# Expert stage of a Perceiver block: token and gate scattered to slots, four sets of expert weights, residual summed per expert and scattered to the output

### What does this kernel compute?

```python
T, E, C = 2048, 8, 256
xt = layernorm(x).reshape(T, 256)
probs = softmax(xt @ Wg);  eidx = argmax(probs);  gate = probs[eidx]
pos = number of earlier tokens of the same expert
keep = pos < C;  flat = where(keep, eidx * C + pos, E * C)   # beyond C: dropped
xd = zeros(E * C, 256).at[flat].set(xt)                      # slots of each expert
h = silu(xd @ W1) * (xd @ W3)                                # per expert, 352 hidden
out = (h @ W2)[flat] * gate * keep
x = x + out + (silu(xt @ sw1) * (xt @ sw3)) @ sw2            # the shared expert too
```

### Which lines change?

While tokens are routed, each token's number and its gate are kept in a small tile (`tag`). During the last tile they are scattered to slots as pairs of two words (`tag_rows`, the memory of the former `expert_out`), sixteen indirect transfers, and read back by slot (`tags`). Weights get four buffers instead of two; all eight blocks of rows are loaded at once after the last scatter. Per expert, POOL gathers the base rows of its slots' tokens from `out` (`rest`), VectorE adds gate times result, and POOL scatters the sums to `out`; empty slots carry a token number out of bounds. The store to `expert_out` and the closing pass are gone. The expert loops are unrolled.

```diff
 # tokens
+V.tensor_copy(tag[:, bass.ds(p.tile * 2, 1)].bitcast(U32), token[:])
+V.tensor_scalar(token[:], token[:], float(P), None, ALU.add)
-V.tensor_scalar(keep[:], pos[:], float(CAP), None, ALU.is_lt)
-V.tensor_tensor(slots[:, bass.ds(p.tile, 1)], flat[:], keep[:], ALU.mult)
-step(V.reciprocal(gate_[:], esum[:]))
-V.tensor_tensor(gates[:, bass.ds(p.tile, 1)], gate_[:], keep[:], ALU.mult)
+V.reciprocal(tag[:, bass.ds(p.tile * 2 + 1, 1)], esum[:])
+V.tensor_tensor(slots[:, bass.ds(p.tile, 1)], flat[:], lmax[:], ALU.add)
...
 # GpSimd
+def put_tags(n):
+    pool.indirect_dma_start(tag_rows, bass.IndirectOffsetOnAxis(ap=slots[:, n:n + 1], axis=0), tag[:, 2 * n:2 * n + 2], None,
+                            bounds_check=E * CAP - 1, oob_is_err=False).then_inc(tagged, 16)
+def last_norm(p):
+    rsqrt(p, "ln1", 0)
+    if p.kind == "last":
+        pool.wait_ge(slot_ready.sem, slot_ready.before(p))
+        pool.wait_ge(tagged, 16)
+        gate()
+        for n in range(TILES - 1):
+            put_tags(n)
+def last_rows(p):
+    scatter(p)
+    if p.kind == "last":
+        put_tags(TILES - 1)
...
-for n in range(TILES):
-    pool.indirect_dma_start(got[n], None, oe_rows, bass.IndirectOffsetOnAxis(ap=slots[:, n:n + 1], axis=0))
+def gather_rest(e):
+    for a in range(2):
+        pool.indirect_dma_start(rest[2 * e + a], None, d["out"], token_of(e, a), bounds_check=TOKENS - 1,
+                                oob_is_err=False).then_inc(gathered[e], 16)
+def put_sums(e):
+    for a in range(2):
+        pool.wait_ge(added.sem, added.at(Period("expert", e), f"a{a}"))
+        pool.indirect_dma_start(d["out"], token_of(e, a), eo[e % 4][:, a], None, bounds_check=TOKENS - 1,
+                                oob_is_err=False).then_inc(put[e % 4], 16)
+pool.wait_ge(base_out.sem, base_out.at(LAST, "o"))
+pool.wait_ge(tags_in[0], 16)
+for e in range(2):
+    gather_rest(e)
+pool.wait_ge(tags_in[1], 16)
+for e in range(2, 3):
+    gather_rest(e)
+for e in range(E):
+    if e + 3 < E:
+        gather_rest(e + 3)
+    put_sums(e)
...
 # SyncE
+for e in range(4):
+    load_up(e)
+sp.wait_ge(filled["3"].sem, filled["3"].at(p, "K7"))
+for e in range(2):
+    load_down(e)
+sp.wait_ge(filled["5"].sem, filled["5"].at(p, "rk3"))
+for e in range(2, 4):
+    load_down(e)
 store_base(p)
 store_base(LAST)
 sp.wait_ge(scattered.sem, scattered.at(LAST, "scat"))
+for e in range(E):
+    sp.dma_start(xrows[e], xd_rows[e * CAP:(e + 1) * CAP, :].rearrange("(p a) c -> p a c", p=P)).then_inc(rows_in[e], 16)
+for e in range(4, E):
+    q = Period("expert", e - 4)
+    sp.wait_ge(filled["2"].sem, filled["2"].at(q, "h"))
+    load_up(e)
+    sp.wait_ge(filled["D"].sem, filled["D"].at(q, "dn"))
+    load_down(e)
...
 # TensorE
+for e in range(E):
+    if e + 1 < E:
+        expert_up(Period("expert", e + 1), e + 1)
+    if e + 2 < E:
+        expert_turn(Period("expert", e + 2), e + 2)
+    expert_down(Period("expert", e), e)
...
 # ScalarE
+act.wait_ge(tagged, 16 * (TILES + 1))
+for k, (e0, e1) in enumerate(TAG_PARTS):
+    act.dma_start(tags[:, e0:e1], tag_rows[CAP * e0:CAP * e1].rearrange("(e p a) c -> p e (a c)", p=P, a=2))
+expert_turn(Period("expert", 0))
+for e in range(E):
+    expert_exp(Period("expert", e), e)
+    if e + 1 < E:
+        expert_turn(Period("expert", e + 1))
...
 # VectorE
+def expert_sums(p, e):
+    dve.wait_ge(tags_in[0 if e < 2 else 1], 16)
+    dve.wait_ge(gathered[e], 2 * 16)
+    if e >= 4:
+        dve.wait_ge(put[e % 4], 2 * 16)
+    dve.wait_ge(filled["D"].sem, filled["D"].at(p, "dn"))
+    for a in range(2):
+        V.scalar_tensor_tensor(eo[e % 4][:, a], Db[:, DIM * a:DIM * (a + 1)], tags[:, e, 2 * a + 1:2 * a + 2],
+                               rest[2 * e + a], ALU.mult, ALU.add).then_inc(added.sem, 1)
+    dve.wait_ge(added.sem, added.at(p, "a1"))
+    V.memset(junk[:], 0.0).then_inc(drained["D"].sem, 1)
+for e in range(E):
+    expert_hidden(Period("expert", e), e)
+    if e:
+        expert_sums(Period("expert", e - 1), e - 1)
+expert_sums(Period("expert", E - 1), E - 1)
```

More of the change, by code:

```diff
@@ L57 @@
 N_CONST = sum(CONSTS.values())
-DVE_STEPS = dict(pro=54, full=53, last=29, expert=0)
-POOL_STEPS = dict(pro=37, full=40, last=5, expert=0)
+DVE_STEPS = dict(pro=56, full=52, last=28, expert=0)
+POOL_STEPS = dict(pro=37, full=40, last=6, expert=0)
 class Period:
@@ L70, in __init__ @@
         self.early = 0 if kind == "pro" else i + 1
-KINDS = (("pro", 1), ("full", TILES - 1), ("last", 1), ("expert", E // 2))
+KINDS = (("pro", 1), ("full", TILES - 1), ("last", 1), ("expert", E))
 PRO = Period("pro")
@@ L188, in slot_events @@
     names = {p.kind: [s for s in steps_of("PE", p) if slot in SLOTS[s]] for p in (PRO, FULL, LAST)}
-    names["expert"] = {"0": ["h0", "h1"], "1": [], "2": ["h0", "h1"], "3": [], "4": [], "5": [], "D": ["dn0", "dn1"], "E": ["xt0", "xt1"]}[slot]
+    names["expert"] = {"0": ["h"], "1": [], "2": ["h"], "3": [], "4": [], "5": [], "D": ["dn"], "E": ["xt"]}[slot]
     return Events(sem, **names)
@@ L310, in build @@
         pos = sb("pos", [P, 1])
-        keep = sb("keep", [P, 1])
         flat = sb("flat", [P, 1])
-        gate_ = sb("gate_", [P, 1])
         slot_s = sb("slot_s", [P, 1], U32)
+        tag = sb("tag", [P, 2 * TILES])
         slots = sb("slots", [P, TILES], U32)
-        gates = sb("gates", [P, TILES])
+        token = sb("token", [P, 1])
+        tags = sb("tags", [P, E, 4])
         sig = sb("sig", [P, FC, P])
@@ L415, in build @@
         slot_ready = Events(sem("slot_ready"), full=["h"], last=["h"])
-        sig_ready = Events(sem("sig_ready"), full=["h"], last=["h"], expert=["h0", "h1"])
-        sig_exp = Events(sem("sig_exp"), full=["e", "l"], last=["e", "l"], expert=["e0", "l0", "e1", "l1"])
+        sig_ready = Events(sem("sig_ready"), full=["h"], last=["h"], expert=["h"])
+        sig_exp = Events(sem("sig_exp"), full=["e", "l"], last=["e", "l"], expert=["e", "l"])
         scattered = Events(sem("scattered"), 16, pro=["zeros"], full=["scat"], last=["scat"])
+        tagged = sem("tagged")
+        tags_in = [sem(f"tags_in{k}") for k in range(2)]
+        TAG_PARTS = ((0, 2), (2, E))
         start_dve = Events(sem("start_dve"),
                            pro=["ones"] + steps_among("DVE", PRO, ["low", "wk", "wt", "gg", "wql", "W0l", "W1l"]))
[L422 to L429, removed]
+        rows_in = [sem(f"rows_in{e}") for e in range(E)]
+        up_in = [sem(f"up_in{e}") for e in range(E)]
+        down_in = [sem(f"down_in{e}") for e in range(E)]
+        gathered = [sem(f"gathered{e}") for e in range(E)]
+        added = Events(sem("added"), expert=["a0", "a1"])
+        put = [sem(f"put{k}") for k in range(4)]
         sc_open = sem("sc_open")
@@ L441, in build @@
         LATE_LOADS = ((wg[:], d["wg"]), (sw13[:], d["sw13"]), (sw2[:], d["sw2"]))
-        xd_rows, oe_rows = d["xd"], d["oe"]
+        xd_rows, tag_rows = d["xd"], d["oe"].rearrange("n (a c) -> (n a) c", c=2)
         block = ctx.enter_context(nc.Block())
         spare = [w[:, :, :].rearrange("p k n -> p (k n)").bitcast(F32) for w in (wq_hi, wq_lo, wqk_hi, wqk_lo)]
-        ew13 = [x[:, 0:KC * 2 * FC * P].rearrange("p (k w f) -> p k w f", k=KC, w=2) for x in spare[0:2]]
-        ew2 = [x[:, 0:FC * DIM].rearrange("p (f n) -> p f n", f=FC) for x in spare[2:4]]
@@ L449, in build @@
-        xd = [ctxn[:, 2 * k:2 * k + 2].rearrange("p a k n -> p a (k n)") for k in range(2)]
-        xdT = rkb[:, 0].rearrange("p g n -> p (g n)")[:, 0:KC * CAP].rearrange("p (k n) -> p k n", k=KC)
-        esig = [x[:, FC * DIM:FC * (DIM + CAP)].rearrange("p (f n) -> p f n", f=FC) for x in spare[2:4]]
-        ehT = [pT_words[k][:, 0:FC * CAP].rearrange("p (f n) -> p f n", f=FC) for k in range(2)]
-        eo = [flat_view(oT[:, 4 * k:4 * k + 4], "p a n", 2) for k in range(2)]
-        fin = [x[:, :].rearrange("p b n -> p (b n)").rearrange("p (a c) -> p a c", c=DIM) for x in
-               (qpT, rkx[:].rearrange("p a k n -> p (a k) n"))]
@@ L456, in build @@
-        fin = [f[:, 4 * k:4 * k + 4] for f in fin for k in range(2)]
-        got = [pxT[:, 2 * n:2 * n + 2, :].rearrange("p a n -> p (a n)") for n in range(8)]
-        got += [px[:, 2 * n:2 * n + 2, :].rearrange("p a n -> p (a n)") for n in range(8)]
+        ew13 = [x[:, 0:KC * 2 * FC * P].rearrange("p (k w f) -> p k w f", k=KC, w=2) for x in spare]
+        rkx_words = rkx[:].rearrange("p a k n -> p (a k n)")
+        ew2 = [w[:].bitcast(F32)[:, 0:FC * DIM] for w in (wk_hi, wk_lo)] + [rkx_words[:, FC * DIM * k:FC * DIM * (k + 1)] for k in range(2)]
@@ new lines, in build @@
+        ew2 = [w.rearrange("p (f n) -> p f n", f=FC) for w in ew2]
+        row_homes = [rkb[:].rearrange("p a g n -> p (a g n)"), qpT[:].rearrange("p b n -> p (b n)")]
+        row_homes = [x[:, 2 * DIM * k:2 * DIM * (k + 1)] for x in row_homes for k in range(4)]
+        xrows = [x.rearrange("p (a c) -> p a c", c=DIM) for x in row_homes]
+        prob_words = prob[:].rearrange("p b g s -> p (b g s)")
```

(143 more changed lines are left out.)

### What did one profiled run look like?

One profiled execution on the slowest core, in us unless ns is written; L12 is line 12 of the kernel. 1 busy time (PEld: TensorE's weight loads), 2 busy tenths in 40 slices (PEclk: granted clock), 3 DMA queues, 4 the chain that ended last, 5 costly groups with the idle time before them and its releaser, 6 DMA issues.

```text
span 1457.0 us, 34962 instructions
## 1 busy us (share of the span) xinstructions
PE 1274.8 (87%) x10526; PEld 856.9 (59%) x10526; DVE 916.5 (63%) x3300; ACT 892.3 (61%) x3736; POOL 541.9 (37%) x1337
## 2 busy tenths in 40 slices
PE   5777999999999999999999999999999999846781
PEld 2554666666666666666656566666666666535661
DVE  6744767677676767676767676767666776631212
ACT  4455676767675757585767677676767676611330
POOL 2044252626262534344353525252526262400004
PEclk9998999999999999999999999999999999956986
DMA  9100000101010101010000000000101011003434
GB/s 372 42 23 12 21 23 11 33 11 34 11 33 11 34 11 33 7 34 11 26 18 23 22 17 28 16 22 15 29 11 33 11 33 69 6 1 106 142 112 130
DMA packets 41183, 59.58 MB, mean 41 GB/s; under 512 B 5094, under 2 KB 35953, under 8 KB 40096
## 3 DMA queue, kind: packets, MB, share of 16 engines
q1 hardware_dynamic: 36880, 50.73, 10.9%
q0 software_dynamic: 2064, 6.14, 1.3%
q10 hardware_dynamic: 2176, 2.10, 0.4%
HBM read 48.62 MB, written 10.49 MB: 41 GB/s over the span
## 4 chain that ended last, share of the span: by engine, by line
PE 51%; DVE 16%; issue 8%; ACT 8%; POOL 5%; DMA 3%; POOLq 0%; SPq 0%; DVEq 0%; ACTq 0%
PE AB L603 25%; PE Db L603 9%; PE Eb L603 7%; DVE kst L1345 3%; PE C L603 3%; DVE rq L1402 2%; DMA ctxn<-expert_rows 2%; PE C L728 2%; PE C L743 2%; POOL prob L1202 2%; ACT AB L961 1%; ACT prob L1031 1%; DVE pT L1529 1%; DVE px L1611 1%; ACT wt_q L953 1%
## 5 line engine op out<-in xcount | busy, mean ns | idle before, releaser
L961 ACT ACTIVATE AB<-AB 128x128 f32<-128x128 f32 (+1 forms) x1160 | 304.9, 263 | 108.2 <-PE AB L603 105.1
L1157 POOL TENSOR_TENSOR pjunk<-pjunk 128x1 f32<-128x1 f32 x288 | 57.1, 198 | 681.4 <-DVE sinv L1524 387.0
L1345 DVE BATCH_NORM_STATS2 kst<-AB 128x6 f32<-128x256 f32 x512 | 181.7, 417 | 110.1 <-PE AB L603 110.1
L603 PE MATMUL AB<-wk_hi,c_hi 128*128 128x512 f16 x512 | 199.7, 390 | 21.8 <-POOL c_lo L1163 10.0
L961 ACT ACTIVATION_READ_ACCUMULATOR AB<-AB 128x1 f32 (+1 forms) x1160 | 218.1, 188 | 0.0
L603 PE MATMUL AB<-wk_lo,c_hi 128*128 128x512 f16 x512 | 197.8, 386 | 0.0
L603 PE MATMUL AB<-wk_hi,c_lo 128*128 128x512 f16 x512 | 197.3, 385 | 0.0
L1031 ACT ACTIVATE prob<-prob,nbias,rq 128x257 f32<-128x257 f32 x256 | 150.7, 593 | 8.0 <-DVE nbias L1519 8.0
L1202 POOL TENSOR_SCALAR prob<-prob,sinv 128x257 f32<-128x257 f32 x256 | 129.9, 507 | 20.2
L603 PE MATMUL AB<-ctxT,qpT 128*128 128x257 f32 x512 | 123.2, 383 | 11.4 <-ACT pxT L1063 11.4
L603 PEld LDWEIGHTS AB<-wk_hi,c_hi 128*128 128x128 f16 x512 | 50.9, 99 | 103.7 <-issue 32.5
(11 more groups left out here) (270 smaller groups left out, 2853.7 us busy)
## 6 DMA issues: line engine op xcount, KB each, us to landing
ctxT<-in_ctxT SPq DMA_DIRECT2D x64, 128.5 KB, 2.1
ctxn<-in_ctxn SPq DMA_DIRECT2D x64, 128.0 KB, 2.1
wq_hi<-in_w SPq DMA_DIRECT2D x4, 768.0 KB, 5.0
wq_lo<-in_w SPq DMA_DIRECT2D x4, 768.0 KB, 6.6
expert_rows<-base POOLq DMA_DIRECT2D x1, 2048.0 KB, 15.6
xin<-in_x SPq DMA_DIRECT2D x16, 128.0 KB, 2.2
prob<-in_wqT SPq DMA_DIRECT2D x1, 2048.0 KB, 19.3
xres<-in_x SPq DMA_DIRECT2D x16, 128.0 KB, 2.0
```

Of the source, the lines that this page charges most:

```text
L603: return pe.matmul(out, lhsT, rhs, start=start, stop=stop)
L961: ins = nc.scalar.activation(k, k, ACT.Square, accum_out=sums[0:m, h:h + 1])
L1157: own.mark(pool.tensor_tensor(pjunk[:, 0:1], pjunk[:, 1:2], pjunk[:, 1:2], ALU.mult))
L1345: ins = V.bn_stats(stats[:, 0, 2 * half + n], AB[0:m, 2 + half, 2 * D * n:2 * D * (n + 1)])
```

### What were the times without the change?

| what | value |
|---|---|
| time, median of 3 | 1458.09 us (1456.29 to 1460.52) |
| the profiled execution: span | 1457.0 us |
| TensorE (PE) busy | 1274.8 us, 87% |
| VectorE (DVE) busy | 916.5 us, 63% |
| ScalarE (ACT) busy | 892.3 us, 61% |
| GpSimd (POOL) busy | 541.9 us, 37% |
| the profiled execution from 1340 to 1430 us: PE busy, granted clock | 71.53 us of 90, 0.83 to 1.00 |
| from 1430 us to the end: PE busy, POOL busy | 0.00, 15.25 us of 27 |

### Faster or slower?

Run time went down by 2.6%.

The changed kernel takes 1418.1 us (median of 4, 1415.96 to 1421.66) against 1457.82 us before, a ratio of 0.974 (95% interval 0.972 to 0.976). Its profiled execution, the slowest of the four (1421.66 us), spans 1419.8 us, that of before 1457.0.

A forecast was written before the change was run, and what follows sets the result against it. No engine bounded the old tail; TensorE should bound the changed expert stage. Start 1335.7 plus 69.7 us (7.6 + 38.1 + 3.2 + 20.8) gives about 1406 with gaps, plus about 5 for the tail: 1412 us, range 1404 to 1425.

The forecast's parts named there:

- waits for rows make up the old expert loop: Old kernel from 1290 us to the end, 167 us: waits for an expert's rows take 20.9%, 34.9 us.
- TensorE would bound the expert stage: Expert stage after the change: TensorE's projections and transposes take 69.7 us, ending at about 1406 with small gaps.
- the weights have to stand three experts ahead: Expert stage: rows asked for at once and weights three experts ahead let TensorE bound it; no separate size given.
- The first up projection was to start as before at 1335.7 us: Start of the expert stage: first up projection starts unchanged at 1335.7 us and takes 7.6 us, engine still cold.
- The tail was put at about 5 us after the last down projection: Kernel end: one sum, two scatter issues of 0.95 us, one landing of 2.4; about 5 us instead of some 30.
- POOL's new work stays off the path: Last tile: fifteen tag scatters, 14 us, fit in 24.0 us of waiting; expert stage: about 4 us per 8.5 us turn.
- the way to no gain: Expert stage: POOL's four transfers each land before the next, turn 13.4 us, end about 1458; chances 0.02 within 0.3%, 0.03 slower.

### Why the prediction held, and where 6 us went missing

The prediction said faster, 1412 us within 1404 to 1425; the measured time is 1418.1 us, against 1457.8 before. Times within the program are those of its profiled execution, which is the slowest of the four and has a span of 1419.8 us.

**The main cause of the gain is two changes of nearly the same size.** The order of the requests for rows: with all eight blocks of rows asked for at once, each into its own place, and TensorE's loop unrolled, the old kernel took 1436.7 us instead of 1456.4, and its expert stretch fell from 93 to 72.0 us. In the old kernel TensorE had waited for rows five times in this stretch, 13.7 us in all, and down projections behind such a wait took up to 4.3 us instead of 2.6 (with the transposes before it at a granted clock of 0.66, in part the lower level of 1.2 GHz). The closing pass: the changed kernel with two sets of weights took 1415.3 us, 21.4 us less than that one, and from the last down projection to the end it is 9.4 us instead of 30.2.

**That waits for rows make up the old expert loop** was right in substance. The prediction read 34.9 us of loads of rows from the chain; only part of that was TensorE standing still, as the loads ran on beneath its projections. What held the requests up, it said, was the buffer of two experts earlier and the next weights. The trace shows SyncE waiting at the load of the next down weights for a down projection, 61.6 us in six waits, and the rows were asked for behind that and the up weights.

**That TensorE would bound the expert stage** was right. From the first up projection to the last down projection about 70 us were forecast, 1335.7 to 1406, and 70.6 measured (1339.8 to 1410.4). That the length fits so well is in part luck: six of the eight up projections took 5.18 us and not 5.4, and two waits of 0.7 and 1.3 us, more than its small gaps, made up for it. Each turn is up 5.18, transposes 0.44, down 2.59 us, with nothing between them; TensorE's idle time in the stretch fell from 16.2 to 2.7 us.

**That the weights have to stand three experts ahead** was named together with the rows as the reason, and is not needed. With two sets of weights the changed kernel took 1415.3 us, and TensorE waited 0.19 us for weights, once: a load that takes 8.0 us fits beneath a turn of 8.2. There is no slack left in that, but no gain in more either.

**The first up projection was to start as before at 1335.7 us.** This step failed: it started at 1339.8. Of the 4.1 us, 1.3 lie ahead of the last scatter and belong to the spread of the runs. The other 2.9 are the first load of rows, 5.7 us instead of 2.8. A scatter of 128 pieces of 8 bytes stands between the scatter of rows and that load. With that scatter left out, a gather of 1 KB rows in its place and the tags read back earlier, the load took 2.9 us. With the scatter there, it still took 5.5 us with the seven other loads held back, and 5.6 with the rows in 1 KB pieces. The prediction priced the fifteen tag scatters before it by POOL's time, and put at nothing what the sixteenth does to the load behind it. The Trainium skill, "DMA: Bandwidth & Descriptors", section "Issuing engines are not separate DMA queues", says that transfers started by different engines run on the same 16 DMA engines and interleave. The trace agrees: a scatter from POOL's queue held up a load from SyncE's, at 16 to 33 GB/s for four microseconds. That a transfer of POOL's stands there is not enough by itself, as the gather shows. The Trainium skill, "DMA: Bandwidth & Descriptors", section "Specifications", says that pieces under 512 bytes make a DMA engine read, modify and write. No run here shows whether that or something else about this scatter makes the stall.

**The tail was put at about 5 us after the last down projection.** This term was mis-sized: 9.4 us. One sum (0.49 us), two scatters of 0.97 and their landing were counted, and SyncE was indeed through 5.2 us after the last down projection. What was left out is that POOL, which issued the last scatter, closes only when its drain is done, 5.4 us after that scatter's descriptors were written at 1414.1, at 1419.5. With the last expert's sums stored by SyncE to unused memory and POOL's last scatter one expert earlier, the tail took 5.1 us, and POOL's drain again ended 5.3 us after the descriptors of its last scatter. The Trainium skill, "Perfetto Trace Analysis", section "DMA Instruction — SWDGE (GPSIMD)", says that the profiler ends such an instruction when its descriptors are written, not when the data have moved. The trace agrees: the last scatter's row ends at 1414.1, SyncE's wait for it at 1415.6.

**That POOL's new work stays off the path** was right but for the sixteenth tag scatter. The fifteen others took 19.2 us, not 14, because 0.3 us lie between one and the next beside the 0.97 of each; they still left 7.9 us free before the second normalisation. The four transfers of an expert, put at about 4 us of POOL, took 5.2: they follow each other at 1.3 us, and none waits for the landing of the one before. So the way to no gain, in which each has to land first and a turn takes 13.4 us, did not come about: the turn is 8.2 us. (Eight such turns behind the first up projection would have ended at 1450.5 us by their own sum, not at 1458.)

The start (4.1 us late), the stage (0.3 us longer) and the tail (3.9 us longer than the 5.5 between 1406 and 1411.5) add up to 8.3 us, the distance from 1411.5 to the span of 1419.8.

### What carries over to other kernels?

Look at the order of requests in one queue before adding buffers: a load whose data have been ready for long can be stuck behind a wait and a larger load for another consumer, and asking for it early was worth nearly as much here (19.7 us) as dropping a whole pass (21.4). It took eight places for rows in place of two, while two more sets of weights gave nothing. A pass at the end that only gathers and adds is worth folding into the stage that makes its data, if the engine for the transfers has room beneath the bound one: 5.2 us of POOL in a turn of 8.2. A tail is priced to the end of the last engine, not to the last landing, and a small scatter is priced also by what is requested right behind it.

### What did the runs show of the hardware that was not expected?

- With one indirect scatter of 128 pieces of 8 bytes right in front, a load of 256 KB took 5.3 to 5.7 us in the changed kernel and in the four variants that kept the scatter, and 2.9 us in the one without it, where a gather of 1 KB rows stood in the same place. Why is open.
- POOL's closing drain ended 5.3 to 5.4 us after the descriptors of its last indirect scatter were written (1414.06 to 1419.5; with the last scatter an expert earlier 1404.6 to 1409.9), in the first case some 4 us after the landing. In the kernel before, the drain ended 4.2 us after the descriptors of POOL's last gather (1450.3 to 1454.5), ahead of the last stores at 1456.6. What sets this time is open.
